# A four-layer graph kernel: all engines reordered, the wide scale by transposition, sums of squares added up by ScalarE

## The edit

- Every engine has a new order of its blocks within a turn. Blocks are placed by a lag of their own for each engine, `t.back(lag)`, instead of by the stage; lags of different engines are counted from different origins. PSUM banks are dealt out anew. Many waits that the new order implies are gone.
- The wide scale is made by transposing the broadcast columns (`spread`) instead of multiplying them with the identity.
- The turned `square` tile (four transpositions) is summed by ScalarE with copies that accumulate, instead of by products with ones.
- The update gate's result `gru` is transposed in the same TensorE turn as its products end; before, in the next turn.
- One of the operands of the distances moves from VectorE to ScalarE; `hom` is scaled and subtracted in one pass; the sum for `degree` moves from VectorE to GpSimd.
- GpSimd splits the weights of the 17-tap convolution ahead of all turns; before, in the second turn.

```diff
-LAG = {"N": 0, "A1": 1, "A2": 2, "B1": 3, "B2": 4, "C": 5}
-TURNS = GROUPS + LAG["C"]
+FIRST_TURN, LAST_LAG = -1, 9
...
+    def back(self, lag):
+        return Group(self.n - lag)
...
+    for n in range(FIRST_TURN, GROUPS + LAST_LAG):
+        turn(Turn(n))
...
+            def spread(out, columns):
+                for b in range(PER):
+                    last = pe.transpose(out[:, b, :], columns[:, b:b + 1].to_broadcast([P, P]), identity[:, :])
                 return last
...
-                    pe.wait_ge(square_ready, g.upto())
-                    pe.wait_ge(hidden_ready[3], g.upto())
-                    for b in range(PER):
-                        last = pe.matmul(bank[1][:, 0, b:b + 1], square[:, b, :], ones[:, 0:1],
-                                         start=True, stop=True, skip_group_check=True)
-                    last.then_inc(rms_done, 1)
...
-                    per_graph(bank[0], lambda b: rms_scale[:, b:b + 1].to_broadcast([P, P]),
-                              lambda b: identity[:, :]).then_inc(rms_wide_done, 1)
...
+                g = t.back(3)
+                if g.real:
+                    split_product(bank[5][:, :, :], "ih", 2 * P, x_conv_hi[:, :, :], x_conv_lo[:, :, :], start=False).then_inc(n_done, 1)
+                    pe.wait_ge(tanh_r_ready, g.upto())
+                    split_product(bank[2][:, :, :], "hh", 1 * P, h0_hi[g % 2][:, :, :], h0_lo[g % 2][:, :, :], stop=False).then_inc(z_hidden_done, 1)
+                g = t.back(2)
...
+                    odd_conv_taps(bank[1][:, :, 0:HALF + 2], range(0, 2))
+                    odd_conv_taps(bank[1][:, :, 0:HALF + 2], range(6, 8))
+                g = t.back(3)
+                if g.real:
+                    split_product(bank[2][:, :, :], "ih", 1 * P, x_conv_hi[:, :, :], x_conv_lo[:, :, :], start=False)
+                    split_product(bank[2][:, :, :], "ih", 3 * P + 1 * P, nmp_hi[:, :, :], nmp_lo[:, :, :], start=False, stop=False).then_inc(z_nmp_done, 1)
+                g = t.back(2)
+                if g.real:
+                    odd_conv_taps(bank[1][:, :, 0:HALF + 2], range(4, 6))
+                    odd_conv_taps(bank[1][:, :, 0:HALF + 2], range(2, 4)).then_inc(odd_conv_1_done, 1)
...
+                    even_conv_taps(by_parity(bank[3]), range(0, 3))
+                    even_conv_taps(by_parity(bank[3]), range(6, 9))
+                g = t.back(3)
+                if g.real:
+                    pe.wait_ge(gru_steps, g.steps(2, 2))
+                    turned(bank[4], gru).then_inc(gru_turned, 1)
...
+                g = t.back(5)
+                if g.real:
+                    pe.wait_ge(square_ready, g.upto())
+                    turned(bank[1], square).then_inc(square_turned, 1)
...
+                    pe.wait_ge(gate_summed, g.upto(-2))
+                    pe.wait_ge(rms_scale_ready, g.upto())
+                    spread(bank[5], rms_scale).then_inc(wide_done, 1)
...
+                    act.wait_ge(square_turned, g.upto())
+                    for b in range(PER):
+                        last = act.activation(square[:, b, :], bank[1][:, b, :], ACT.Copy, accum_out=square_sum[:, b:b + 1])
+                    last.then_inc(square_summed, 1)
...
+                    act.activation(left[0:32, :, :], bank[0][0:32, :, :], ACT.Identity, bias=twice_se[0:32, :], scale=2.0)
...
-                    dve.tensor_tensor(hom[:, :, :], bank[1][:, :, :], scale, ALU.mult).then_inc(hom_ready, 1)
...
-                    dve.tensor_tensor(hom[:, :, :], hom[:, :, :], f_het[:, :, :], ALU.subtract).then_inc(difference_ready, 1)
...
+                    for b in range(PER):
+                        last = dve.scalar_tensor_tensor(out=hom[:, b, :], in0=bank[7][:, b, :], scalar=deg_scale[:, b:b + 1],
+                                                        in1=f_het[:, b, :], op0=ALU.mult, op1=ALU.subtract)
+                    last.then_inc(difference_ready, 1)
...
+                    dve.wait_ge(square_summed, g.upto())
+                    dve.tensor_scalar(mean_square[:, :], square_sum[:, :], square_bias[:, :], HID * RMS_EPS, ALU.add, ALU.max).then_inc(mean_square_ready, 1)
...
+            split_conv2()
+
             def turn(t):
-                if t.A1.first: split_conv2()
```

More of the change, by code:

```diff
@@ L102, with __init__ @@
 class Turn:
[L104 to L108, removed]
+    def __init__(self, n):
+        self.n = n
+    def back(self, lag):
+        return Group(self.n - lag)
 def turns(turn):
-    for t in range(TURNS):
-        turn(Turn(t))
+    for n in range(FIRST_TURN, GROUPS + LAST_LAG):
+        turn(Turn(n))
 def graph_layers(nc, d_x, d_adj, d_adj_rows, d_weights, d_split, d_columns, d_rows, d_out):
@@ L519, in turn @@
+                g = t.back(2)
+                if g.real:
+                    if g.first: pe.wait_ge(pool_setup, CONV2_READY)
+                    pe.wait_ge(pair_lo_ready, g.upto())
+                    pair_conv_taps(by_parity(bank[3]), range(0, 3))
+                    even_conv_taps(by_parity(bank[3]), range(3, 6))
+                g = t.back(1)
+                if g.real:
                     pe.wait_ge(h0_lo_ready, g.upto())
-                    if t.B1.past(0): pe.wait_ge(x1_ready, t.B1.upto())
@@ new lines, in turn @@
+                    pe.wait_ge(h1n_ready, g.upto())
+                    turned(bank[2], h1n).then_inc(h1_turned, 1)
+                g = t.back(1)
+                if g.real:
+                    per_graph(bank[6], lambda b: h0[g % 2][:, b, :], lambda b: weight("msg")).then_inc(message_done, 1)
+                g = t.back(6)
+                if g.real:
+                    pe.wait_ge(silu_ready, g.steps(4, 4))
+                    per_graph(bank[0], lambda b: silu[1][:, b, :], lambda b: weight("W2", P, 1 * P), start=False, stop=False).then_inc(out_1_done, 1)
@@ L722, in gram_parts @@
                 act.activation(gram_hi[:, :], bank[3][:, 0, :], ACT.Copy).then_inc(gram_hi_ready, 1)
+            gram_parts()
             def turn(t):
-                if t.N.first: gram_parts()
-                g = t.A2
+                g = t.back(7)
                 if g.real:
-                    act.wait_ge(odd_conv_done, g.upto())
-                    if g.past(1): act.wait_ge(odd_conv_added, g.upto(1))
-                    act.activation(odd_conv[:, :, :], bank[6][:, :, 0:HALF + 2], ACT.Identity, scale=bn_scale[:, 1:2]).then_inc(odd_conv_ready, 1)
@@ L732, in turn @@
[L732 removed]
+                    act.wait_ge(scaled_ready, g.steps(1, 3))
+                    act.activation(silu[0][:, :, :], hidden[0][:, :, :], ACT.Tanh, scale=half_rms[:, 0:1]).then_inc(silu_tanh_ready, 1)
+                g = t.back(5)
                 if g.real:
[L735 to L739 removed]
@@ new lines, in turn @@
+                g = t.back(4)
+                if g.real:
+                    act.wait_ge(z_nmp_done, g.upto())
+                    act.activation(gate_z[:, :, :], bank[2][:, :, :], ACT.Tanh, bias=gate_bias[:, 1:2], scale=0.5).then_inc(tanh_z_ready, 1)
+                g = t.back(7)
+                if g.real:
+                    act.wait_ge(scaled_ready, g.steps(2, 3))
+                    act.activation(silu[2][:, :, :], hidden[2][:, :, :], ACT.Tanh, scale=half_rms[:, 2:3]).then_inc(silu_tanh_ready, 1)
@@ L758, in turn @@
+                g = t.back(3)
+                if g.real:
+                    act.wait_ge(odd_conv_1_done, g.upto())
+                    act.activation(odd_conv[:, :, :], bank[1][:, :, 0:HALF + 2], ACT.Identity, scale=bn_scale[:, 1:2]).then_inc(odd_conv_ready, 1)
+                g = t.back(6)
+                if g.real:
+                    act.wait_ge(bias3_ready, g.upto())
                     for b in range(PER):
@@ L779, in turn @@
-                g = t.A2
+                    act.activation(agg_hi[:, :, :], bank[5][:, :, :], ACT.Copy)
+                    act.activation(agg[:, :, :], bank[5][:, :, :], ACT.Copy).then_inc(agg_ready, 1)
+                g = t.back(2)
+                if g.real:
+                    act.wait_ge(conv1_done, g.upto())
+                    act.activation(c1[:, :, :].rearrange("p (s b) j -> p s b j", s=2),
+                                   bank[7][:, :, :].rearrange("p b (j s) -> p s b j", s=2), ACT.Relu, bias=bn_bias[:, 0:1],
+                                   scale=bn_scale[:, 0:1]).then_inc(c1_ready, 1)
@@ new lines, in turn @@
+                g = t.back(7)
+                if g.real:
+                    act.wait_ge(scaled_ready, g.steps(3, 3))
+                    act.activation(silu[1][:, :, :], hidden[1][:, :, :], ACT.Tanh, scale=half_rms[:, 1:2]).then_inc(silu_tanh_ready, 1)
+                g = t.back(3)
+                if g.real:
+                    act.wait_ge(dist_done, g.upto())
+                    act.activation(masked[:, :, :], bank[2][:, :, :], ACT.Exp).then_inc(affinity_ready, 1)
+                g = t.back(4)
@@ new lines, in turn @@
+                g = t.back(3)
+                if g.real:
```

(177 more changed lines are left out.)

1057 lines of the change are left out of this document (383 added, 674 removed).

## The program it belongs to

```python
def layer(x): h = relu(layernorm(x)); return x + gnn(h)
# L0: convolution over nodes (1 tap, then 17 taps), Gaussian-kernel message passing, GRU
r = sigmoid(gi_r + gh_r); z = sigmoid(gi_z + gh_z)
nn_ = tanh(gi_n + r * gh_n)
out = (1.0 - z) * nn_ + z * x
# L1
f_hom = adj @ (x @ theta * norm) * norm; f_het = x @ W_h
out = elu(gate * f_hom + (1 - gate) * f_het)
# L2: layernorm again, adj @ h @ W_rel + h @ W_root
# L3
agg = epsilon * x + adjacency @ x
h = agg @ W1 + b1
h = silu(h * rsqrt(mean(square(h), -1) + 1e-6) * rms_weight)
out = h @ W2 + b2
```

## The kernel as it stood

| | |
|---|---|
| time, median of 3 runs | 1298.65 us (1297.76 to 1299.07) |
| the profiled execution | 1296.33 us |
| its span | 1294.5 us |
| TensorE busy | 1226.0 us (95%) |
| VectorE busy | 1145.1 us (88%) |
| ScalarE busy | 843.0 us (65%) |
| GpSimd busy | 616.4 us (48%) |
| mean granted TensorE clock | 0.983 |
| chain that ended last | TensorE 83%, VectorE 9%, issue 5% |

### Its profile

How to read it: one execution, slowest core, us unless ns; L and a number is a source line. 1 busy time by engine, 2 the same in 40 slices (tenths; PEclk the granted TensorE clock), 3 DMA queues, 4 the chain that set the end, 5 groups by cost and what they waited for, 6 DMA issues and landing times.

```text
span 1294.5 us, 26946 instructions
## 1 busy us (share of the span) xinstructions
PE 1226.0 (95%) x8668; PEld 1129.9 (87%) x8668; DVE 1145.1 (88%) x3106; ACT 843.0 (65%) x1734; POOL 616.4 (48%) x686
## 2 busy tenths in 40 slices
PE   2999999999999999999999999999999999999665
PEld 2988999999999999999999999999999999998555
DVE  6588999999999999999999999999999999988763
ACT  1556667677676766777667676766767767676442
POOL 4344445544544455455445545544555454444421
PEclk9999999999999999999999999999999999999877
DMA  4010001111100011111001111100011100000000
GB/s 150 1 50 25 9 26 34 34 34 34 34 16 19 34 33 34 34 34 34 9 26 34 34 34 34 34 10 26 34 34 34 33 34 26 4 23 17 9 9 17
DMA packets 19289, 38.29 MB, mean 30 GB/s; under 512 B 2256, under 2 KB 2256, under 8 KB 19024
## 3 DMA queue, kind: packets, MB, share of 16 engines
q1 hardware_dynamic: 19152, 36.57, 8.4%
HBM read 28.18 MB, written 8.39 MB: 28 GB/s over the span
## 4 chain that ended last, share of the span: by engine, by line
PE 83%; DVE 9%; issue 5%; ACT 1%; DMA 1%; POOL 0%; DVEq 0%; SPq 0%; POOLq 0%; ACTq 0%
PE bank L372 23%; PE bank L384 18%; PE bank L385 17%; PE bank L386 17%; PE bank L378 4%; PE bank L592 2%; DVE perceptron L1161 2%; PE bank L667 1%; DVE hom L1137 1%; DVE h0n L973 1%; DVE silu L1172 1%; DMA rows<-in_rows_dram 1%; DVE hom L1132 1%; DVE norm_stats L961 1%; DVE mix L1154 1%
## 5 line engine op out<-in xcount | busy, mean ns | idle before, releaser
L1358 POOL TENSOR_TENSOR h_less_n<-h,candidate 128x512 f32<-128x512 f32 x32 | 41.1, 1286 | 329.6 <-ACT candidate L918 329.6
L384 PE MATMUL bank<-c_hi,weights_hi 128*128 128x256 f32 (+1 forms) x544 | 163.6, 301 | 0.0
L386 PE MATMUL bank<-c_hi,weights_lo 128*128 128x256 f32 (+1 forms) x544 | 156.5, 288 | 0.0
L385 PE MATMUL bank<-c_lo,weights_hi 128*128 128x256 f32 (+1 forms) x544 | 156.1, 287 | 0.0
L372 PEld LDWEIGHTS bank<-weights,silu 128*128 128x128 f32 x1024 | 127.5, 200 | 24.8 <-DVE silu L1172 22.2
L372 PE MATMUL bank<-weights,silu 128*128 128x128 f32 x1024 | 133.8, 287 | 9.1 <-DVE silu L1172 7.7
L1275 POOL TENSOR_TENSOR norm_scale<-norm_scale,minus_half 128x4 f32<-128x4 f32 x128 | 133.9, 1046 | 10.7
L1333 POOL TENSOR_TENSOR rms_scale<-mean_square,minus_half 128x4 f32<-128x4 f32 x32 | 33.3, 1041 | 216.7 <-DVE mean_square L1101 216.7
L384 PEld LDWEIGHTS bank<-c_hi,weights_hi 128*128 128x128 f32 x544 | 103.7, 191 | 0.4 <-issue 0.3
L385 PEld LDWEIGHTS bank<-c_lo,weights_hi 128*128 128x128 f32 x544 | 103.2, 190 | 0.1
L386 PEld LDWEIGHTS bank<-c_hi,weights_lo 128*128 128x128 f32 x544 | 103.1, 190 | 0.0
(11 more groups left out here) (225 smaller groups left out, 4344.0 us busy)
## 6 DMA issues: line engine op xcount, KB each, us to landing
x_in<-in_x_dram SPq DMA_DIRECT2D x32, 256.0 KB, 2.7
adj<-in_adj_dram SPq DMA_DIRECT2D x32, 256.0 KB, 3.0
adj_rows<-in_adj_rows_dram SPq DMA_DIRECT2D x32, 256.0 KB, 3.7
out_dram<-result SPq DMA_DIRECT2D x32, 256.0 KB, 2.0
perceptron<-in_split_dram SPq DMA_DIRECT2D x1, 1088.0 KB, 10.2
perceptron<-in_split_dram SPq DMA_DIRECT2D x1, 944.0 KB, 5.2
weights<-in_weights_dram SPq DMA_DIRECT2D x1, 640.0 KB, 6.3
rows<-in_rows_dram SPq DMA_DIRECT2D x1, 256.0 KB, 7.9
```

The costliest lines, as they stand in the source:

```text
L384: pe.matmul(out, a_hi, hi, start=start, stop=False, skip_group_check=True)
L385: pe.matmul(out, a_hi, lo, start=False, stop=False, skip_group_check=True)
L386: return pe.matmul(out, a_lo, hi, start=False, stop=stop, skip_group_check=True)
L1358: pool.tensor_tensor(h_less_n[:, :, :], h0[g % 2][:, :, :], candidate[:, :, :], ALU.subtract).then_inc(h_less_n_ready, 1)
```

## Expected

The prediction took TensorE to bound the steady part. From 1298.65 us it took 24.8 for replaced products and added 4 for later start and 2 for stalls: about 1280 us; it predicted 1279 us, range 1266 to 1299.

## Measured

New time over old: 0.9466, so faster.

The kernel after takes 1228.63 us (median of 4 runs, 1227.63 to 1229.87) against 1298.2 us before (median of 4 runs): ratio 0.9466, 95% interval 0.9449 to 0.9482, 69.6 us less. The forecast of 1279 us, range 1266 to 1299, had the direction, and 28% of the gain.

A forecast was written before the change was run, and what follows sets the result against it.

The forecast's parts named there:

- TensorE bounds the steady turns at 37.5 us a group: Steady part: TensorE busy 699.24 of 700 us, 18.7 groups there, one each 37.5 us.
- Replacing the two sets of products saves 24.8 us: Wide scale and sums by ones become transpositions on TensorE: 14.1 + 10.7 = 24.8 us less, 0.78 us a group.
- In the steady stretch a new order can hide nothing more: Steady part: only less TensorE work, or new stalls, can move the time; no gain counted for the order.
- Nothing for the draining: Drain, 96.20 us of TensorE work in 134.5 us: one more stage lag against one more hand-over, allowed 0.
- Four microseconds of later start: Start: GpSimd splits the conv2 weights before the first normalisation scale, so the main loop starts 4 us later.
- ScalarE's added copies cost nothing: ScalarE: 128 accumulating copies, 38 us, and one distance operand fit in 211 us idle of 700; counted as nothing.
- Two microseconds of small stalls: Update gate transposed in its own turn, its chain fitting behind a few microseconds of convolution: 2 us allowed for stalls.
- the rival of a stall on the gate chain in each turn: Update gate chain: 1.5 us stall in each of 32 turns, 48 us, giving about 1326 us; slower given 0.16.

The follow-up runs named there:

- the variants of the old order: Kernel before (1297.84 us) with its order kept: new transpositions and ScalarE sums, 1308.11 us; two TensorE blocks moved, 1283.0 us; both edits, 1292.43 us.

## Review

### Why the prediction was right in its direction and wrong in its size

**The main cause is the new order, with the work that moved between the engines along with it, and it has two parts.** With all of the change but the old products (wide scale by multiplication with the identity, squares summed by products with ones) the kernel took 1253.28 us, against 1297.84 before and 1228.63 after. So 44.6 us of the gain come without the transpositions, and 24.7 us from the transpositions within the new order. Of the 44.6 us, 0.46 us a turn (14.7 us) are waits of TensorE that are gone, and 29 us are a shorter filling and draining. That order alone can give the first part is shown by the run with two blocks moved, told below; for the second part no run separates the order from the work moved between VectorE, ScalarE and GpSimd.

**TensorE bounds the steady turns at 37.5 us a group: right in the number, and nearly in the mechanism.** The turn was 37.44 us, but 0.42 us of it were waits that the busy time hid. In the new order, without waits, the turn fell with TensorE's work; in the old order it did not.

**Replacing the two sets of products saves 24.8 us: met by luck in the new order, and not so for the kernel as it was.** In the new order it saved 24.7 us, but not as forecast: 0.91 us in each of 32 turns instead of 0.78, which is 29 us, of which 4 us are missing in filling and draining (the draining took 92.9 us with the old products and 92.3 with the transpositions). The forecast took busy times, which overlap from one product to the next; the distance from start to start gives the price. In the old order the same replacement, with the turned squares put ahead of the products of h1, made the kernel slower, 1308.11 against 1297.84 us. There the saved products stood in a stretch (from the scaling of f_hom to the first silu) that VectorE's unbroken work sets at 11.3 to 11.4 us; TensorE's weight loads then waited 1.17 us for the first silu instead of 0.48. The other stretch of the turn, in which the turned squares now stood, grew by 0.45 us, about their 0.43 us. With them left in the place of the products with ones it was not tried. The prediction did not ask which engine set the stretch in which the saving lay.

**In the steady stretch a new order can hide nothing more: the first step that failed.** It rested on TensorE being busy for 699.24 of 700 us. A product is shown as busy for 0.39 us although the next can start 0.23 us after it, so most of a wait of 0.2 us disappears under the tail of the product before it. The waits stood in the weight loads: 0.47 us for silu and 0.38 us for agg_lo in every turn of the kernel before, 0.42 us of TensorE's time by the starts. Moving just two blocks in the old kernel's TensorE order, so that these products stand behind work that was ready, took it from 1297.84 to 1283.0 us and its turn to 36.94 us, that of the new order with the old products (36.98 us). The kernel after has no wait of a weight load between 300 and 900 us.

**Nothing for the draining, a stage more of lag against a hand-over more: the second step that failed, and the larger one.** From the end of the last group's convolution to the end of the kernel it took 111.9 us before and 92.3 us after. With the old products in the new order it took 92.9 us, and in the variants of the old order 112 to 116 us, so it comes with the new order and the work moved, and not with the products. TensorE's idle time in it fell from 37.6 to 22.9 us, its busy time from 74.3 to 69.4, and its granted clock rose from 0.82 to 0.89. The rest of the 25 us, about 5, lies ahead of this stretch, most of it in the filling: at 200 us TensorE had been busy for 174.73 us instead of 170.96. On 16 of the 32 groups the two kernels lie 47.7 us apart, which is 22 us by the group and 26 us once. The times of TensorE's blocks locate most of it: between the last three starts of the fourth layer, and from the last of them to the end, it is 33.6, 27.9 and 25.6 us before, and 25.1, 21.8 and 21.7 us after. So each of the last turns became shorter. Which of the moved hand-overs, or of the moved work, does it was not tried in a run and stays open.

**Four microseconds of later start: too much.** The first transposition of the main loop came at 29.40 instead of 28.33 us.

**ScalarE's added copies cost nothing: right here.** ScalarE was busy for 522.55 of 700 us in the steady turns, and between 300 and 900 us no product and no weight load waited.

**Two microseconds of small stalls, and the rival of a stall on the gate chain in each turn: neither came.** TensorE waited for gru only once, 3.4 us, in the drain.

### What to carry to other kernels

Before calling a TensorE full, look at the waits of its weight loads and at the distance from start to start of its products; a busy share of 99.9% hid a loss of 0.42 us in each turn of 37.4 us. Before counting a saving, find the loop that sets the turn and see whether the saving lies in the half that another engine sets; the same transpositions were worth 24.7 us in one order, and in the other, with the squares turned at another place in the turn, the kernel became 10 us slower. Count filling and draining as a term of its own: here it gave 25 of the 70 us, most of it as each of the last turns became shorter. A total that meets the forecast can be two errors that cancel: compare by the turn as well.

### What the hardware showed that I had not expected

Four fp32 transpositions of 128 x 128 take 0.43 us from start to start, and eight passes of four fp32 products 0.89 us, also where the products have a single column: the products with ones (128 x 1) still took 0.81 us ahead of another fp32 block, about 0.10 us for each pass. There an output of 1 column instead of 128 moved the price by only 0.08 us.
